# Four graph layers on one core: merged second dense layer, narrower spread products, squares on ScalarE, a third own-row buffer

## What was changed

The second dense layer is computed from the rows that the first one reads: `w12` is the product of the two layers' centred weights, and the first norm's factor and then the second's are applied afterwards (`ta`, `t3`). So `t2d` and its transpose fall away, and the first product is only squared: its last column carries the weights of the bias term, which `bq` copies out and `sums` combines. The products of `spr` read `sm`, a copy of the selection whose first column in each chunk is the column that the one-column products read before. In passes 3 and 4 the rows are summed while the residual is added, and ScalarE squares them, in place of the statistics on VectorE. The ring `own` has three buffers in place of two, `sf` four in place of three, `z` three in pass 3. The durations that the scheduler is given are changed throughout. The diff, cut to its core:

```diff
-            add(("V", "t2", d), 0.96, [("T", f"l1{c}", d), ("V", "ratio", d + 1), ("S", "sq2", d - 1), ("T", "t2t1", d - 1)], h=c)
-            add(("T", "t2t", d), 0.6, [("V", "t20", d), ("V", "t21", d)], h=c, bank="ring", emptied=[("S", f"t2t{c}", d)])
-            add(("S", "t2t", d), 0.58, [("T", f"t2t{c}", d), ("T", "l21", d - 1)], h=c)
-            add(("T", "l2", d), 1.85, [("S", "t2t0", d), ("S", "t2t1", d)], h=c, bank="ring", emptied=[("V", f"t3{c}", d)])
+            add(("V", "bq", d), 0.12, [("T", f"l1{c}", d), ("V", "sums", d + 1)], h=c)
+            add(("S", "sq2", d), 0.9, [("V", f"bq{c}", d), ("V", "sums", d + 1)], h=c)
+            add(("T", "l2", d), 1.85, [("V", "yb", d)], h=c, bank="ring", emptied=[("V", f"ta{c}", d)])
+            add(("V", "ta", d), 0.9, [("T", f"l2{c}", d), ("V", "ratio", d + 1), ("V", "ud", d - 3)], h=c)
+            add(("V", "t3", d), 0.87, [("V", f"ta{c}", d), ("V", "ratio", d + 2)], h=c)
...
-    both = {"got": Ring(4, 0, stop), "own": Ring(2, 0, stop), "s8": Ring(2, 0, stop), "sf": Ring(3, 0, stop), "res": Ring(3, 0, stop)}
+    both = {"got": Ring(4, 0, stop), "own": Ring(3, 0, stop), "s8": Ring(2, 0, stop), "sf": Ring(4, 0, stop), "res": Ring(3, 0, stop)}
...
-                put(("V", "st", q), 2.9, total + [("V", "sh", q - 2)] * (i >= 2))
-                put(("G", "rs", q), 1.05, here("Vst") + [("S", "norm", q - 2)] * (i >= 2))
+                put(("S", "sqv", q), 2.1, total + [("V", "sv", q - 2)] * (i >= 2))
+                put(("V", "sv", q), 0.2, here("Ssqv") + [("V", "sh", q - 2)] * (i >= 2))
+                put(("G", "rs", q), 1.05, here("Vsv") + [("S", "norm", q - 2)] * (i >= 2))
...
             elif name == "spr":
                 for k in range(K):
-                    c = slice(k * g.heads, (k + 1) * g.heads)
-                    T.matmul(o[:, c], sf_[:, k * P:(k + 1) * P], fm[:, par, c], start=True, stop=(p != HOPS))
                     if p == HOPS:
-                        T.matmul(o[:, c], lgt[0:g.heads, par, k * P:(k + 1) * P], ident[0:g.heads, 0:g.heads], start=False, stop=True)
-                        T.matmul(o[0:1, 2 * hk + k * g.heads:2 * hk + (k + 1) * g.heads], col0[:, k, i:i + 1],
-                                 by_chunk(rec_of(q), recv_w)[:, k, FEAT:recv_w], start=True, stop=True)
-                    m = T.matmul(o[0:1, hk + k * g.heads:hk + (k + 1) * g.heads], col0[:, k, i:i + 1], fm[:, par, c], start=True, stop=True)
+                        T.matmul(o[:, k * w:(k + 1) * w], sm[:, par, k * P:(k + 1) * P], by_chunk(rec_of(q), recv_w)[:, k, recv_w - w:recv_w], start=True, stop=False)
+                        m = T.matmul(o[:, k * w:(k + 1) * w], lgt[0:g.heads, par, k * P:(k + 1) * P], ident[0:g.heads, 0:w], start=False, stop=True)
+                    else:
+                        m = T.matmul(o[:, k * w:(k + 1) * w], sm[:, par, k * P:(k + 1) * P], fm[:, par, k * w:(k + 1) * w], start=True, stop=True)
...
+            elif name in ("sq20", "sq21"):
+                o = filled_bank(eng, f"l1{h}", d)
+                for k in (2 * h, 2 * h + 1):
+                    i = S.activation(squares[:, k, 0:FEAT - 1], o[:, (k % 2) * FEAT:(k % 2 + 1) * FEAT - 1], ACT.Square, scale=1.0 / 16, accum_out=d_acc[:, 0, k:k + 1])
...
             elif name == "selm":
-                for k in range(K):
-                    m = S.mul(sm[:, par, k * P:(k + 1) * P], sf_of(q)[:, k * P:(k + 1) * P], lastc[:, k, i:i + 1])
+                if p == HOPS:
+                    for k in range(K):
+                        S.mul(to_sm[:, k, 1:P], sel[:, k, 1:P], lastc[:, k, i:i + 1])
+                else:
+                    S.copy(to_sm[:, :, 1:P], sel[:, :, 1:P])
+                S.copy(to_sm[:, :, 0], col0[:, :, i]).then_inc(at("l_sm"), 1)
...
-            for k in range(K):
-                i = V.bn_stats(l_bn[:, par, k, :], res_of(q)[:, k, :])
+        def add_rows(eng, q, sem, value):
+            for k in range(K):
+                m = V.scalar_tensor_tensor(res_of(q)[:, k, :], res_of(q)[:, k, :], 0.0, xo_of(q)[:, k, :], ALU.add, ALU.add, accum_out=l_sv[:, par, 0, k:k + 1])
```

More of the change, by code:

```diff
@@ L278, in schedule @@
             b = ring("got", q)
-            put(("G", "gather", q), 5.2, s + prior("Ggather") + gone(b, {x: [chunk[x]] for x in range(7)}), landing=2.5)
+            put(("G", "gather", q), 4.6, s + prior("Ggather") + gone(b, {x: [chunk[x]] for x in range(7)}), landing=2.5)
             b = ring("own", q)
@@ L282, in schedule @@
             if p == 0:
-                put(("G", "own", q), 5.2, s + prior("Gown") + gone(b, used), landing=2.5)
-                add(("G", "end", q), 5.2, s + prior("Gend"), rank=q - 10.0, landing=2.5)
+                put(("G", "own", q), 4.4, s + prior("Gown") + gone(b, used), landing=2.5)
+                add(("G", "end", q), 4.4, s + prior("Gend"), rank=q - 10.0, landing=2.5)
                 b = ring("rec", q)
@@ L527, in build_program @@
         wd2 = sb("wd2", [P, 2, FEAT])
+        w12 = sb("w12", [P, 2, FEAT])
+        c2 = sb("c2", [P, FEAT])
+        cbs = sb("cbs", [P, 1])
         w3 = sb("w3", [P, 2, FEAT])
@@ L569, in build_program @@
         d_sum = sb("d_sum", [P, 3, K])
+        d_b = sb("d_b", [P, K])
+        d_q = sb("d_q", [P, K])
         d_nm = sb("d_nm", [P, 2, K])
@@ L609, in build_program @@
             mean_w = tb("mean_w", [P, 8])
+            wd1t = tb("wd1t", [P, 2, FEAT])
+            bs_t = tb("bs_t", [P, 2, P])
+            last_w = tb("last_w", [P, 2])
+            bias_w = tb("bias_w", [P, 2])
             aw_col = tb("aw_col", [P, 1])
@@ L708, in build_program @@
         fills = [(counted[e], ev_no[n, q]) for _, (e, n, q) in filled["ring"]]
-        sq_no = {part: no + 1 for no, part in enumerate(part for part in order["S"] if part[0] in ("sq2", "sq3", "sqn", "squ"))}
-        dense_names = {"x0", "x1", "w10", "w11", "w20", "w21", "y1r0", "y1r1", "bny0", "bny1", "l10", "l11", "l20", "l21", "l30", "l31", "t2t0", "t2t1", "t3t0", "t3t1",
-                       "xt0", "xt1", "rx0", "rx1", "h0", "h1", "nr0", "nr1", "yb0", "yb1", "yb", "mo", "sums", "root", "ratio", "t20", "t21", "t30", "t31",
-                       "sq2", "sq3", "hd0", "hd1", "rl0", "rl1", "sqn", "ud", "squ", "ln", "xin", "dst"}
+        squared = [part for part in order["S"] if part[0] in ("sq20", "sq21", "sq3", "sqn", "squ", "sqv")]
+        counted_ = [part for part in squared if part not in ev_no]
+        sq_done = {part: ("s_out", ev_no[part]) if part in ev_no else ("d_sq", counted_.index(part) + 1) for part in squared}
+        sq_before = dict(zip(squared[1:], squared))
+        dense_names = {"x0", "x1", "w10", "w11", "w20", "w21", "y1r0", "y1r1", "bny0", "bny1", "l10", "l11", "l20", "l21", "l30", "l31", "t3t0", "t3t1",
+                       "xt0", "xt1", "rx0", "rx1", "h0", "h1", "nr0", "nr1", "yb0", "yb1", "yb", "mo", "sums", "root", "ratio", "ta0", "ta1", "t30", "t31",
+                       "bq0", "bq1", "sq20", "sq21", "sq3", "hd0", "hd1", "rl0", "rl1", "sqn", "ud", "squ", "ln", "xin", "dst"}
         n_w = 21 + P // cols1
@@ L819, in rec_of, with z_of @@
             return rec[:, large["rec"].slot(q)]
+        def z_of(q):
+            slot = large["z"].slot(q)
+            return z[:, slot, 0:K * FEAT] if slot < 2 else sm[:].rearrange("p t m -> p (t m)")
         def xo_of(q):
@@ L866, in tensor_prep @@
                 i = T.transpose(bank(1)[:, c * P:(c + 1) * P], b2p[:, c * P:(c + 1) * P], ident[:])
+            i.then_inc(at("w_pe"), 1)
+            eng.wait_ge(at("w_d"), 1)
+            for m in range(2):
+                for c in range(2):
+                    T.transpose(bank(0)[:, m * FEAT + c * P:m * FEAT + (c + 1) * P], wd1[:, c, m * P:(m + 1) * P], ident[:])
+                i = T.transpose(bank(1)[:, m * P:(m + 1) * P], bs_c[:, m * P:(m + 1) * P], ident[:])
+            i.then_inc(at("w_pe"), 1)
+            eng.wait_ge(at("w_d"), 2)
+            for c in range(2):
+                for m in range(2):
+                    T.matmul(bank(2)[:, c * FEAT:(c + 1) * FEAT], wd1t[:, m, c * P:(c + 1) * P], wd2[:, m, :], start=(m == 0), stop=(m == 1))
+            for m in range(2):
+                i = T.matmul(bank(3)[:, 0:FEAT], bs_t[:, m, :], wd2[:, m, :], start=(m == 0), stop=(m == 1))
             i.then_inc(at("w_pe"), 1)
@@ L944, in tensor_dense @@
                 half_product(eng, name, d, h, y1t[:, d % 2], wd1)
-            elif kind == "t2t":
-                for c in range(2):
-                    eng.wait_ge(at("v_out"), ev_no[f"t2{c}", d])
-                turn_rows(eng, name, d, h, t2d)
             elif kind == "l2":
-                for c in range(2):
-                    eng.wait_ge(at("s_out"), ev_no[f"t2t{c}", d])
-                half_product(eng, name, d, h, t2t, wd2)
+                eng.wait_ge(at("d_yb"), 2 * d + 2)
+                half_product(eng, name, d, h, y1t[:, d % 2], w12)
             elif kind == "t3t":
-                for c in range(2):
```

(98 more changed lines are left out.)

222 lines of the change are left out of this document (99 added, 123 removed).

## The computation

```python
x = _layernorm(x + _L0_gnn_ref(x, edge_index, W1, b1, W2, b2, a))          # two hypergraph convolutions, prelu
x = _layernorm(x + _L1_gnn_ref(x, src, dst, W_s, b_s, W_r, b_r, a_w, a_b)) # GATv2, 8 heads of 32
x = _layernorm(x + _L2_gnn_ref(x, edge_index, W, att_src, att_dst, bias, Wp, bp))  # GAT, 4 heads of 32, projection
x = _layernorm(x + _L3_gnn_ref(x, edge_index, W, att_src, att_dst, bias))  # GAT, 4 heads of 64, relu, l2 norm

def _layernorm(x, axis=-1, eps=1e-05):
    m = jnp.mean(x, axis=axis, keepdims=True)
    v = jnp.var(x, axis=axis, keepdims=True)
    return (x - m) / jnp.sqrt(v + eps)
```

## Baseline

| what | value |
|---|---|
| time, median of 3 runs | 6987.79 us (6983.35 to 6995.7) |
| the profiled execution's own time | 7024.81 us |
| its span | 7021.7 us |
| TensorE matmul busy | 5667.4 us (81%) |
| VectorE busy | 4528.4 us (64%) |
| ScalarE busy | 3686.6 us (53%) |
| GpSimd busy | 3000.6 us (43%) |
| mean granted TensorE clock | 0.849 |

### Profiler output for the unedited kernel

One profiled execution on the slowest core, in us unless ns is written; L12 is line 12 of the kernel. 1 busy time (PEld: TensorE's weight loads), 2 busy tenths in 40 slices (PEclk: granted clock), 3 DMA queues, 4 the chain that ended last, 5 costly groups with the idle time before them and its releaser, 6 DMA issues. The chain is left out here.

```text
span 7021.7 us, 98841 instructions
## 1 busy us (share of the span) xinstructions
PE 5667.4 (81%) x26448; PEld 4212.8 (60%) x26448; DVE 4528.4 (64%) x12189; ACT 3686.6 (53%) x11047; POOL 3000.6 (43%) x2581
## 2 busy tenths in 40 slices
PE   2477777799999999888889889888899999655554
PEld 1345555576776667666666666666677777433333
DVE  7344444445445658788886787778677777666665
ACT  0255555566668885555554444444555555544444
POOL 1455555422224435555534545444222222356564
PEclk7788888899999999999998888888999999655555
DMA  1144444433335654444433444333333333333332
GB/s 49 51 139 134 139 133 153 154 117 129 125 114 191 203 186 169 172 166 165 163 139 125 138 142 142 132 131 110 111 127 126 124 129 113 101 111 111 114 119 81
DMA packets 362743, 926.00 MB, mean 132 GB/s; under 512 B 66872, under 2 KB 140715, under 8 KB 362198
## 3 DMA queue, kind: packets, MB, share of 16 engines
q1 hardware_dynamic: 271078, 702.73, 28.9%
q0 software_dynamic: 91120, 216.96, 10.4%
HBM read 568.39 MB, written 361.72 MB: 132 GB/s over the span
## 5 line engine op out<-in xcount | busy, mean ns | idle before, releaser
L2137 POOL DMA_INDIRECT got<-hop,end_i x600 | 625.9, 1043 | 1038.7 <-PE psum L990 742.3
L2137 POOL DMA_INDIRECT got<-tab,end_i x600 | 652.2, 1087 | 744.2 <-PE psum L1097 578.3
L1097 PE MATMUL psum<-got,sf 128*128 128x264 f32 (+2 forms) x1200 | 485.3, 495 | 360.8 <-DVE got L1874 265.5
L990 PE MATMUL psum<-got,sf 128*128 128x256 f32 x1600 | 528.7, 414 | 222.8 <-ACT got L1244 136.2
L1097 PEld LDWEIGHTS psum<-got,sf 128*128 128x128 f32 x1200 | 245.1, 244 | 512.8 <-DVE got L1874 353.7
L1244 ACT COPY got<-psum 1x256 f32<-1x256 f32 x796 | 282.3, 355 | 488.2 <-PE psum L990 333.7
L990 PEld LDWEIGHTS psum<-got,sf 128*128 128x128 f32 x1600 | 304.4, 205 | 376.5 <-issue 263.6
L912 PE MATMUL psum<-xt,w 128*128 128x512 f32 x784 | 403.5, 642 | 105.0 <-ACT xt L1125 87.4
L933 PE MATMUL psum<-h_t,w 128*128 128x512 f32 x784 | 383.8, 613 | 56.4 <-issue 56.4
L899 PE MATMUL psum<-wd,y1t 128*128 128x256 f32 x1568 | 403.3, 403 | 23.0 <-DVE h_t L1646 22.3
L899 PE MATMUL psum<-wd,t2t 128*128 128x256 f32 x1568 | 393.2, 396 | 29.8 <-DVE h_t L1646 28.7
(11 more groups left out here) (413 smaller groups left out, 15604.1 us busy)
## 6 DMA issues: line engine op xcount, KB each, us to landing
own<-hop SPq DMA_DIRECT2D x150, 512.0 KB
x_t<-res SPq DMA_DIRECT2D x150, 512.0 KB
xo<-x_t SPq DMA_DIRECT2D x150, 512.0 KB
hop<-res SPq DMA_DIRECT2D x100, 512.0 KB
x_in<-in_x SPq DMA_DIRECT2D x98, 512.0 KB
out<-hd SPq DMA_DIRECT2D x98, 512.0 KB
tab<-tab SPq DMA_DIRECT2D x50, 536.0 KB
own<-tab SPq DMA_DIRECT2D x50, 536.0 KB
```

Of the source, the lines that this page charges most:

```text
L990: T.matmul(o, sf_of(q)[:, k * P:(k + 1) * P], got_of(q)[:, k * FEAT:(k + 1) * FEAT], start=(p < 3), stop=True).then_inc(at("l_agg"), 1)
L1097: T.matmul(bank(3 + k % 2)[:, 0:g.ext], sf_[:, k * P:(k + 1) * P], got_of(q)[:, k * g.width:k * g.width + g.ext], start=True, stop=True).t ...
L2137: eng.indirect_dma_start(out=dst, out_offset=None, in_=table, in_offset=bass.IndirectOffsetOnAxis(ap=idx, axis=0), bounds_check=rows_ - 1, ...
```

## Measured

Run time went down by 3.6%.

The changed kernel takes 6736.77 us (median of 4 runs, 6714.32 to 6743.83) against 6988.37 us of the kernel before; the ratio is 0.9639, with a 95% interval of 0.9618 to 0.9659, so 251.6 us less. The profiled execution has a span of 6712.5 us. It took 6714.32 us, 22 us under the median, and that of the kernel before 7024.81 us, 36 us over its median, so spans and passes read from the two profiles differ by more than the times do.

What follows compares the result with a forecast made beforehand. TensorE, with link work and dense tiles, was taken to bound the kernel until about 6100 us, then a half-clock chain of short steps. Gains less ScalarE's 45 us and 10 us of preparation gave -220 us: 6770 us, range 6620 to 6920.

Steps and rivals of the forecast that it cites:

- narrower spread products: Link attention passes: two sets of 400 one-column products leave TensorE, 154 us in all, of which 110 us gained, tail included.
- 10 us of preparation: Extra preparation work in the changed kernel, counted as about 10 us lost.
- squares on ScalarE: VectorE loses 140.5 us of statistics, 30 us gained; ScalarE's squares and copies delay its chain copies, 45 us lost.
- third own-row buffer: Acts on GpSimd's 335.9 us of waiting for own rows to be used up, where TensorE has room: 30 us gained.
- transposes of the second layer: Dense tiles: TensorE loses the transposes of t2d, 125.6 us, counted as 105 us at its busy shares.
- claim about the tail: Last stretch: the spread's products, 2.5 us a group on the chain, get about 1 us shorter for some 45 groups.
- slower ending: Squares and mask copies delay ScalarE's link-chain copies, 2 us in 150 groups; half-clock tail lengthens: about 7090 us; slower 0.07.

## Review

### Why the forecast total came near, though its terms did not

The forecast was 6770 us (6620 to 6920), as a sum of -220 us; the change is worth -251.6 us (6988.37 to 6736.77 us). When the change is built up part by part, the merged second layer and the narrower spread products, booked at 205 us after 10 us of preparation, gave 88 us: 31 for the merge together with the scheduler's new durations, 57 for the products. The squares on ScalarE and the larger rings of buffers, booked at 15 us after 45 us lost by ScalarE (for the squares and for the mask copies of the spread), gave 160 us: 85 and 75 (of the rings only the third own-row buffer was booked). Two errors of over 100 us in opposite directions cancelled, and that is luck.

**The main cause of the gain that the runs show** is the pair of parts that was booked at almost nothing: the statistics of the link norms taken from VectorE, and the larger rings, above all the third own-row buffer. They gave 160 of the 248 us that the parts of this build-up add up to. Both act where the link groups are a chain of steps, the first above all in the first attention pass, the second in the tail, the part of the last pass behind the last dense tile.

**The squares on ScalarE** were forecast as a small loss, 30 us gained by VectorE and 45 us lost by ScalarE. Added to a kernel that had the new durations, the merge and the narrow spread, they took 85 us off (6896.68 to 6811.32 us), and with the statistics put back on VectorE the changed kernel ran about 126 us slower by its ratio to the kernel before (0.982 against 0.9639), some 35 us either way. The first attention pass went from 1222 to 1110 us in one case and from 1231 to 1099 us in the other; in the second it also holds three dense tiles fewer, which the last pass holds instead, at 66 us. With the statistics VectorE was busy for 80 and 81% of that pass. On the link chain two waits fell in both cases: ScalarE's norm waited 91 and 103 us for VectorE with the statistics there, 32 and 54 us without, and GpSimd's gathers 175 and 184 us for TensorE's sums, against 112 and 77 us. This is the term that was most mis-sized: it priced VectorE by busy time alone and took ScalarE's extra work as delay on the link chain. No row stood behind the 45 us, and ScalarE was at 46% in that pass and had room. Each of these kernels has an order of its own, so 85 and 126 us are the worth of the squares in two orders, not in all. The Trainium skill, in Perfetto Trace Analysis, section Optimizing Scalar/DVE Operations, says that moving work which either engine can do from VectorE to ScalarE may make sense where VectorE is saturated; here it did so with VectorE at 80 and 81% of that pass, by 85 and 126 us.

**The third own-row buffer** was booked at 30 us, in the first pass, where GpSimd waited 335.9 us for own rows to be used up. That step had the wrong place. In the changed kernel this wait is 298.2 us with two buffers and 255.8 us with three, on the merge alone 306.6 and 303.1 us, and the first pass got 36 us shorter in the one comparison and 4 us longer in the other. What the buffer changes is the tail, where no dense work hides a delay: from one link group to the next it took 18.0 us with two buffers and 15.9 us with three in the changed kernel, 18.5 and 16.5 us on the merge alone. The seven profiled kernels with two buffers lie between 17.9 and 18.6 us, the four with three between 15.9 and 16.5 us. Over some 43 groups that is about 90 us; the whole kernel gained about 50 us (0.9711 with two, 0.9639 with three) and 81 us on the merge alone. Where the rest went was not traced, and how the buffer speeds the tail is not shown.

**The transposes of the second layer**, which the merge removes, were booked at 105 us, their 125.6 us of TensorE time at that engine's share. That step failed: it took the engines' order as given. The merged layer alone, under the old durations, ran 147 us slower than before; the new durations alone ran 108 us slower; both together ran 31 us faster than before. The merge also gives VectorE work, 80 us of busy time under the old durations and 62 us under the new. What the merge is worth by itself can't be told from these runs, because every edit makes the scheduler issue another order. In the changed kernel the durations weigh nothing that can be measured (0.9646 with the old ones, 0.9639 with the new). A term for the durations, in either direction, was missing from the sum.

**The narrower spread products** were booked at 110 us, with some 45 us of them in the tail. Added to the kernel with the new durations and the merge, they took 57 us off in all (6953.85 to 6896.68 us). The work removed was well sized, 134 us of TensorE busy time against 154 forecast. The claim about the tail failed: there 33 groups passed in 600 us both with and without them, so the products were not what ended last.

**The 10 us of preparation** nearly hold: with the merge the first gather of a link group starts at 250.1 us, without it at 235.8 us, under the same durations.

**The slower ending** that was named, ScalarE standing in the way of the link chain, did not come. The other half of it, dense work that ends at the wrong place, did in part: GpSimd stood still for 309.7 us at the head of the last pass, waiting for the dense rows, and the last pass grew from 1007 to 1196 us while the one before it shrank from 1093 to 884 us. That wait was not removed by itself. But in the changed kernel with the old durations it is 62.7 us, and the time is the same; TensorE is busy with dense tiles for 264 of 290 us of it, work that has to be done somewhere.

### What to carry to other kernels

Where a static order is made from estimated durations, any edit moves the order. Here new durations alone, with the same instructions, cost 108 us, and one and the same merge lost 147 us under the old durations and gained 139 us under the new: run each part on and off in two settings before a gain is put down to it. When passes are compared, count the filler work in each first. Look for the gain in the stretch where the engine's work is in a serial chain, as in the first attention pass, rather than by its busy share over the whole kernel. In a tail without filler work, a third buffer was worth about 2 us a group, and the removal of products from an engine that waits there nothing that shows.

### What the runs showed of the hardware

Fewer instructions did not always mean less TensorE time: with the merge under the old durations TensorE ran 25,682 matmuls in 5679.1 us at a mean granted clock of 0.839, and before 26,448 in 5667.4 us at 0.849. Under the new durations the same merge took 94.5 us off TensorE's busy time (5671.5 to 5577.0 us), at 0.855 both times.

A small copy on VectorE took ten times as long when it met a product of GpSimd. This is a stretch of the changed kernel in order of time (start, duration, engine), and the copy's line over the kernel (minimum, median and maximum in ns):

```profile
4107.64 2.27 DVE L2053 TENSOR_TENSOR got<-got,pp 128x1024 f32<-128x1024 f32 x1
4108.79 2.89 POOL L2268 TENSOR_TENSOR own<-own,pp 128x1024 f32<-128x1024 f32 x1
4109.83 1.89 DVE L2054 COPY got<-pp 128x32 f32<-128x32 f32 x1
```

```profile
L2054 DVE COPY got<-pp x50: 160/182/2355, 3575.4 to 4595.6; 128x32 f32<-128x32 f32 x50
```

A copy of 32 elements a partition, 182 ns in the median, took 1.89 us here and ended as GpSimd's product did. It is no rare case: 24 of the 50 copies took over 1 us, in the kernel before too, and each of these ended within 0.1 us of the end of an operation of GpSimd. The Trainium skill, in SBUF — State Buffer, section Who interferes with whom, says that VectorE and GpSimd share one pair of ports as an exclusive lock, that a copy can take it, and that a VectorE operation with two inputs in SBUF contends with a GpSimd operation that reads SBUF; the copies here agree with that, and no run took GpSimd's product away.
